# Cross-attention with a squared-ReLU feed-forward: the split of the squares moved from VectorE to GpSimd, the output bias folded into U

## The diff under test

The squares read one factor from PSUM, where the hidden units lie before the ReLU, and no longer both from SBUF. The split of the squares into high and low part goes from DVE to GpSimd, at the places in GpSimd's order that the diff shows. GpSimd no longer adds the output bias to x; an eighth of the bias is added to each head's part of U as it is copied out of PSUM, since the probabilities of a head sum to one. PE's waits that guard the hidden units' bank follow the squares, and PE waits for the last two results before it loads the flag.

```diff
@@ -41,7 +41,7 @@
     return not isinstance(t, int) or 0 <= t < tiles
 
 
-def program(nc, x_p, xt_p, ctx_p, wq_p, wk_p, wv_p, wo_p, bo, wsr_p, ws2, w1, w2, out):
+def program(nc, x_p, xt_p, ctx_p, wq_p, wk_p, wv_p, wo_p, bo_p, wsr_p, ws2, w1, w2, out):
     B, TQ, D = out.shape
     TK = ctx_p.shape[2] // B
     H = wo_p.shape[1]
@@ -89,7 +89,8 @@
         a_lo = sb("a_lo", [P, DCH, B, HK], F32R)
         u_hi = sb("u_hi", [P, B, KC, D], F32R)
         u_lo = sb("u_lo", [P, B, KC, D], F32R)
-        bo_sb = sb("bo_sb", [P, D])
+        bo_sb = sb("bo_sb", [P, DCH])
+        bo_head = sb("bo_head", [P, DCH])
         wsr_sb = sb("wsr_sb", [P, DCH, NL])
         ws1_c = sb("ws1_c", [P, DCH, FE])
         wr_sq = sb("wr_sq", [P, DCH, E])
@@ -108,7 +109,6 @@
 
         x_sb = sb("x_sb", [P, TILES, D])
         xt_sb = sb("xt_sb", [P, TQ // P, DCH, B, P])
-        xb_sb = sb("xb_sb", [P, 2, D])
         x1_sb = sb("x1_sb", [P, TILES, D])
 
         assert TILES == 2 * H and H * D == 2 * H * P
@@ -217,7 +217,7 @@
         exp_done = sem("exp_done")
         recip_ready = sem("recip_ready")
         probs_ready = sem("probs_ready")
-        xb_ready = sem("xb_ready")
+        bo_ready = sem("bo_ready")
         pt_done, g_done = sem("pt_done"), sem("g_done")
         pthi_ready, ptlo_ready = sem("pthi_ready"), sem("ptlo_ready")
         pt_last_done, pthi_last, ptlo_last = sem("pt_last_done"), sem("pthi_last"), sem("ptlo_last")
@@ -332,9 +332,9 @@
             load_x_t(0)
             load_x(0)
             sp.dma_start(wsr_sb[:, :, :], wsr_p).then_inc(wsr_in, 16)
+            sp.dma_start(bo_sb[:, :], bo_p).then_inc(bo_in, 16)
             load_context_weights(wv_sb, wv_p, wv_in, wv_tail_in)
             sp.dma_start(wo_sb[:, :, :], wo_p).then_inc(wo_in, 16)
-            sp.dma_start(bo_sb[:, :], bo.rearrange("(a d) -> a d", a=1).broadcast_to([P, D])).then_inc(bo_in, 16)
             sp.dma_start(ws2_sb[:, :], ws2).then_inc(ws2_in, 16)
             for i in range(1, 4):
                 load_x_t(i)
@@ -497,7 +497,7 @@
 
                 pe.wait_ge(g_ready, t)
                 if not isinstance(t, int) or t >= 2:
-                    pe.wait_ge(relu_done, t - 1)
+                    pe.wait_ge(h2_ready, t - 1)
                 if live(t - 2, TILES):
                     if not isinstance(t, int) or t >= 3:
                         pe.wait_ge(y_ready, t - 2)
@@ -586,7 +586,7 @@
             ffn_rows(LAST - 2, 0, late_row_banks[LAST - 2])
             attention(LAST, 0)
             transposes(LAST + 1, 1)
-            pe.wait_ge(relu_done, LAST - 1)
+            pe.wait_ge(h2_ready, LAST - 1)
             hidden(LAST - 1, g_sb)
             pe.wait_ge(wrsq_ready, 1)
             for c in range(DCH):
@@ -596,7 +596,7 @@
             attention(LAST + 1, 1)
             pe.wait_ge(g_ready, LAST + 1)
             pe.wait_ge(y_ready, LAST - 2)
-            pe.wait_ge(relu_done, LAST)
+            pe.wait_ge(h2_ready, LAST)
             hidden(LAST, g_last)
             transposes_x1(TILES, 0)
             late_rows(LAST - 1)
@@ -606,6 +606,7 @@
             late_rows(LAST)
             late_rows(LAST + 1)
 
+            pe.wait_ge(y_late, 2)
             pe.wait_ge(flag_ready, 1)
             any_open = pe.value_load(flag[0:1, 0:1], min_val=0, max_val=1)
             with pe.If(any_open > 0):
@@ -792,15 +793,18 @@
                 pool.tensor_tensor(rows, rows, recip[:, par, hs].unsqueeze(2).broadcast_to([P, H // 2, TK]),
                                    ALU.mult).then_inc(probs_ready, 1)
 
-            def residual(t, par):
-                pool.tensor_tensor(xb_sb[:, par, :], x_sb[:, t, :], bo_sb[:, :], ALU.add).then_inc(xb_ready, 1)
+            def split_units(t, par):
+                wait_apart(pool, h2_ready, t + 1)
+                pool.tensor_copy(h2_hi[:, par, :], h2[:, par, :]).then_inc(h2hi_ready, 1)
+                wait_apart(pool, h2hi_ready, t + 1)
+                pool.tensor_tensor(h2_lo[:, par, :], h2[:, par, :], h2_hi[:, par, :].bitcast(F32),
+                                   ALU.subtract).then_inc(h2lo_ready, 1)
 
             def step(t, par):
                 normalise(t, par, 0)
                 if live(t + 2, TILES):
                     turned_x(t + 2, par)
                 normalise(t, par, 1)
-                residual(t, par)
 
             pool.memset(ident[:, :], 0.0).then_inc(const_ready, 1)
             pool.memset(pow_neg[:, :], -0.5).then_inc(const_ready, 1)
@@ -825,19 +829,17 @@
             turned_x(3, 1)
             normalise(1, 1, 0)
             normalise(1, 1, 1)
-            pool.wait_ge(bo_in, 16)
-            pool.wait_ge(x_in[0], 16)
-            residual(0, 0)
-            residual(1, 1)
             pool.wait_ge(ws2hi_ready, 1)
             pool.tensor_tensor(ws2_lo[:, :], ws2_sb[:, :], ws2_hi[:, :].bitcast(F32), ALU.subtract).then_inc(ws2lo_ready, 1)
+            split_units(0, 0)
             for i in range(1, 4):
                 pool.wait_ge(xt_in[i], 16)
-                pool.wait_ge(x_in[i], 16)
             with pool.Fori(1, TILES // 2 - 1) as j:
                 step(2 * j, 0)
                 rstd_x(j + 1)
+                split_units(2 * j - 1, 1)
                 step(2 * j + 1, 1)
+                split_units(2 * j, 0)
             def rstd_late(first, end):
                 pool.wait_ge(rvar2_done, end)
                 pool.tensor_tensor(rstd2[:, first:end], rvar2[:, first:end], pow_pos[:, first:end], ALU.pow).then_inc(rstd2_ready, 1)
@@ -849,7 +851,6 @@
 
             step(LAST, 0)
             normalise(LAST + 1, 1, 0)
-            residual(LAST + 1, 1)
             pool.wait_ge(recip_ready, 2 * LAST + 4)
             rows = probs[:, 1, HALF:HALF + 2 * TK].rearrange("p (h k) -> p h k", k=TK)
             pool.tensor_tensor(rows, rows, recip[:, 1, H // 2:H // 2 + 2].unsqueeze(2).broadcast_to([P, 2, TK]),
@@ -935,23 +936,13 @@
             def attended(t, par):
 
                 dve.wait_ge(o_ready, t + 1)
-                dve.wait_ge(xb_ready, t + 1)
                 if not isinstance(t, int) or 2 <= t < LAST:
                     dve.wait_ge(x1_kept, 8 * (t - par))
-                dve.tensor_tensor(x1_of(t, par), o_ps[:, 0:D], xb_sb[:, par, :], ALU.add).then_inc(x1_ready, 1)
+                dve.tensor_tensor(x1_of(t, par), o_ps[:, 0:D], x_sb[:, t, :], ALU.add).then_inc(x1_ready, 1)
 
             def squares(t, par):
                 dve.wait_ge(relu_done, t + 1)
-                dve.tensor_tensor(h2_of(t, par), h_relu[:, par, :], h_relu[:, par, :], ALU.mult).then_inc(h2_ready, 1)
-
-            def hi_of_squares(t, par):
-                wait_apart(dve, h2_ready, t + 1)
-                dve.tensor_copy(h2_hi[:, par, :], h2[:, par, :]).then_inc(h2hi_ready, 1)
-
-            def lo_of_squares(t, par):
-                wait_apart(dve, h2hi_ready, t + 1)
-                dve.tensor_tensor(h2_lo[:, par, :], h2[:, par, :], h2_hi[:, par, :].bitcast(F32),
-                                  ALU.subtract).then_inc(h2lo_ready, 1)
+                dve.tensor_tensor(h2_of(t, par), hidden_units(t), h_relu[:, par, :], ALU.mult).then_inc(h2_ready, 1)
 
             def result(t, par):
 
@@ -989,9 +980,7 @@
                     variance_x(t + ahead, par)
                 rvar_x1(t - 1, 1 - par)
                 squares(t - 1, 1 - par)
-                hi_of_squares(t - 1, 1 - par)
                 attended(t, par)
-                lo_of_squares(t - 1, 1 - par)
                 if last_one:
                     return
                 if live(t - 2, TILES):
@@ -1037,6 +1026,8 @@
             dve.wait_ge(wmean_ready, 1)
             dve.tensor_tensor(ws1_c[:, :, :], wsr_sb[:, :, 0:FE],
                               wmean_bank[:, 0:FE].unsqueeze(1).broadcast_to([P, DCH, FE]), ALU.subtract).then_inc(wsr_ready, 1)
+            dve.wait_ge(bo_in, 16)
+            dve.tensor_scalar(bo_head[:, :], bo_sb[:, :], 1.0 / H, None, ALU.mult).then_inc(bo_ready, 1)
             dve.wait_ge(x_in[0], 16)
             all_stats_x(0, 0)
             maxima(0, 0)
@@ -1050,10 +1041,13 @@
             reciprocals(0, 0, 1)
             maxima(2, 0)
             neg_maxima(2, 0)
+            dve.wait_ge(bo_ready, 1)
             for h in range(H):
                 dve.wait_ge(ut_ready, h + 1)
-                dve.tensor_copy(ut_sb[:, :, :, h * TK:(h + 1) * TK],
-                                once_banks[h % 4][:, 0:DCH * BK].rearrange("p (c b k) -> p c b k", c=DCH, b=B)).then_inc(ut_copied, 1)
+                dve.tensor_tensor(ut_sb[:, :, :, h * TK:(h + 1) * TK],
+                                  once_banks[h % 4][:, 0:DCH * BK].rearrange("p (c b k) -> p c b k", c=DCH, b=B),
+                                  bo_head[:, :].unsqueeze(2).unsqueeze(3).broadcast_to([P, DCH, B, TK]),
+                                  ALU.add).then_inc(ut_copied, 1)
                 if h == 2:
                     reciprocals(1, 1, 0)
                 if h == 5:
@@ -1197,7 +1191,7 @@
```

(2 more changed lines are left out.)

## The program it belongs to

```python
x = x + attention(layernorm(x), context)     # 8 heads of 128, softmax over 77 keys, then @ Wo + bo
n = layernorm(x)
x = x + square(relu(n @ Ws1)) @ Ws2 + routed(n)
# routed: top 2 of 8 experts, their weights passed through trunc
```

## The kernel as it stood

| | us |
|---|---|
| median of 3 runs | 116.83 (116.36 to 117.22) |
| the profiled execution, own time / span | 117.8 / 115.9 |
| PE busy | 108.0 (93%) |
| DVE busy | 93.5 (81%) |
| ACT busy | 83.4 (72%) |
| GpSimd (POOL) busy | 66.2 (57%) |

### Its profile

How to read it: one execution, slowest core, us unless ns; L and a number is a source line. 1 busy time by engine, 2 the same in 40 slices (tenths; PEclk the granted TensorE clock), 3 DMA queues, 4 the chain that set the end, 5 groups by cost and what they waited for, 6 DMA issues and landing times.

```text
span 115.9 us, 3000 instructions
## 1 busy us (share of the span) xinstructions
PE 108.0 (93%) x827; PEld 102.0 (88%) x827; DVE 93.5 (81%) x311; ACT 83.4 (72%) x336; POOL 66.2 (57%) x106
## 2 busy tenths in 40 slices
PE   6995999999999899999999999999999999999920
PEld 6993999899998799999999999999999999999610
DVE  0009888659898899999999999999999999888640
ACT  4005935997938979797977979797977989895310
POOL 2005644865461965776676578758656883469050
PEclk9999999999999999999999999999999999999998
DMA  3899999950000020031005001300500050022240
GB/s 104 260 289 420 423 393 404 409 215 3 0 6 0 0 90 3 6 131 50 0 0 181 0 0 61 120 0 0 181 0 0 0 181 0 3 90 90 104 164 9
DMA packets 6392, 12.72 MB, mean 110 GB/s; under 512 B 624, under 2 KB 3184, under 8 KB 6256
## 3 DMA queue, kind: packets, MB, share of 16 engines
q1 hardware_dynamic: 6096, 12.36, 29.1%
q10 hardware_dynamic: 288, 0.26, 0.7%
HBM read 8.42 MB, written 2.10 MB: 91 GB/s over the span
## 4 chain that ended last, share of the span: by engine, by line
ACT 25%; PE 20%; DVE 19%; issue 19%; POOL 6%; DMA 6%; SPq 1%; ACTq 1%; POOLq 1%; DVEq 1%
ACT probs L664 18%; ACT pt_hi L655 7%; DMA wqt_sb<-in_wq_p 6%; DVE bn L877 4%; DVE pt_lo L927 3%; POOL rstd L843 3%; DVE row_max L894 2%; DVE neg_max L902 2%; PE s_ps L412 2%; DVE mv L881 2%; PE g_ps L426 2%; PE s_ps L413 2%; PE s_ps L414 2%; DVE mv L869 2%; DVE wq_mean L1021 1%
## 5 line engine op out<-in xcount | busy, mean ns | idle before, releaser
L664 ACT ACTIVATE probs<-s_ps,neg_max,rstd 128x77 f32<-128x77 f32 x112 | 45.6, 435 | 8.6 <-DVE neg_max L902 8.6
L792 POOL TENSOR_TENSOR probs<-probs,recip 128x308 f32<-128x308 f32 x27 | 19.2, 709 | 22.3 <-DVE recip L908 22.2
L664 ACT ACTIVATION_READ_ACCUMULATOR probs<-s_ps,neg_max,rstd 128x1 f32 x112 | 25.0, 223 | 0.0
L412 PE MATMUL o_ps<-u_hi,pt_hi 128*128 128x256 f32 (+1 forms) x80 | 23.8, 297 | 0.0
L414 PE MATMUL o_ps<-u_lo,pt_hi 128*128 128x256 f32 (+1 forms) x80 | 22.4, 280 | 0.0
L413 PE MATMUL o_ps<-u_hi,pt_lo 128*128 128x256 f32 (+1 forms) x80 | 22.4, 280 | 0.0
L412 PE MATMUL s_ps<-a_hi,xt_hi 128*128 128x308 f32 x64 | 22.0, 344 | 0.0
L413 PE MATMUL s_ps<-a_hi,xt_lo 128*128 128x308 f32 x64 | 19.5, 304 | 0.0
L414 PE MATMUL s_ps<-a_lo,xt_hi 128*128 128x308 f32 x64 | 19.4, 304 | 0.0
L412 PEld LDWEIGHTS o_ps<-u_hi,pt_hi 128*128 128x128 f32 (+1 forms) x80 | 15.1, 188 | 0.2 <-DVE pt_lo L913 0.2
L413 PEld LDWEIGHTS o_ps<-u_hi,pt_lo 128*128 128x128 f32 (+1 forms) x80 | 15.1, 189 | 0.0
(11 more groups left out here) (171 smaller groups left out, 259.2 us busy)
## 6 DMA issues: line engine op xcount, KB each, us to landing
xt_sb<-in_xt_p SPq DMA_DIRECT2D x4, 512.0 KB, 12.0
x_sb<-in_x_p SPq DMA_DIRECT2D x4, 512.0 KB, 12.9
x_sb<-x_tr SPq DMA_DIRECT2D x7, 256.0 KB, 2.4
out<-y_sb SPq DMA_DIRECT2D x6, 256.0 KB, 2.3
wqt_sb<-in_wq_p SPq DMA_DIRECT2D x4, 256.0 KB, 6.7
wo_sb<-in_wo_p SPq DMA_DIRECT2D x1, 1024.0 KB, 10.4
wk_sb<-in_wk_p SPq DMA_DIRECT2D x1, 512.0 KB, 3.8
wv_sb<-in_wv_p SPq DMA_DIRECT2D x1, 512.0 KB, 8.3
```

The costliest lines, as they stand in the source:

```text
L412: pe.matmul(out_ap, hi, rhs_hi, start=first, stop=False)
L664: e = act.activation(probs_of(t)[:, par, h * TK:(h + 1) * TK], s_ps[:, 2 * par + half, (h - half * H // 2) * TK:(h - half * H // 2 + 1) * TK],
L792: pool.tensor_tensor(rows, rows, recip[:, par, hs].unsqueeze(2).broadcast_to([P, H // 2, TK]), ALU.mult).then_inc(probs_ready, 1)
```

## Timing with the edit

Run time went up by 36.7%.

The changed kernel takes 159.83 us (median of 4 runs, 158.92 to 161.02) against 117.03 us before: the ratio is 1.367, with a 95% interval of 1.354 to 1.380. It is 42.8 us slower.

What follows compares the result with a forecast made beforehand. The prediction took a loop through GpSimd's in-order split to bound the kernel at 8.0 to 8.1 us per tile. Adding 34.8 and 3.2, less 0.7 and 0.3, gave 116.8 + 37.0 = 153.8, about 153 us, range 144 to 161.

Steps and rivals of the forecast that it cites:

- the ring: Loop from GpSimd's split through PE, ACT and DVE's squares back to GpSimd: 8.0 to 8.1 us per tile, 2.9 more.
- the tail: End of the kernel, where the bias addition taken off GpSimd was to save 0.7 us.
- split, half, split of x, half on GpSimd: GpSimd's work in series behind the squares: 0.25 + 0.14 + 0.40, then 0.65, 0.54, 0.73 and 0.71, stated as 3.5 us.
- the squares, and the handoff to GpSimd: Last link before GpSimd's split: 0.3 us for squares from PSUM, with no handoff term.
- Twelve turns: Twelve periods between the squares of tile 0 and of tile 12, adding 34.8 us in all.
- The granted clock stays: PE's clock expected to stay full, as in slices where PE is busy only 5 tenths; no time added.
- the delay before tile 14: Wait before tile 14 is transposed, near the end, adding 3.2 us.
- PE's wait for the last two results ahead of its flag load: PE's flag load at the kernel's end, counted as nothing.
- The bias addition taken from the tail: Bias addition gone at the kernel's end, taking off 0.7 us.
- the quicker squares: DVE's squares with one factor from PSUM, taking off 0.3 us.
- DVE's relief: DVE's saved work, mostly hidden; in the opposite case 0.2 us in 13 tiles and 0.7 in tail: 113.5 us; faster 4%.
- the ring of DVE and ACT: Steady loop from pt_lo to the end of the next pt_hi, said to set the old pace of 5.2 us per tile.

## Looking back

### Why the prediction was right on the ring, and missed the clock and the tail

**The main cause: a wait in the wrong place of an in-order engine.** GpSimd runs its program in order. The change puts the split of tile t, which needs DVE's squares of t, ahead of the normalising of tile t+2. The squares come late in the step of DVE that lies one tile on. GpSimd used to be at the second half of t+2 by then (79.25 us, with the squares at 79.52); now both halves wait, and PE's transposes, ACT's copy, DVE's chain and the next squares wait for them. That makes a closed ring. With the same operations on the same engines and the split placed one tile later in GpSimd's order the kernel took 115.26 us, and with the split back on DVE 115.21 us, against 159.83 us with the change and 117.03 us before.

**The period of the ring was predicted at 8.0 to 8.1 us; at full clock it is 8.12 us.** The prediction added up the operations that would stand in series behind the squares. Link by link, from starts in the trace:

| link | predicted, us | measured, us |
|---|---|---|
| split, half, split of x, half on GpSimd | 3.5 | 3.49 |
| PE's three transposes and the handoff | 0.6 | 0.58 |
| pt_hi on ACT | 0.7 | 0.74 |
| DVE from pt_lo to the squares | 2.9 | 2.82 |
| the squares, and the handoff to GpSimd | 0.3 | 0.49 |

The mechanism and its links are right. The sum was helped by a slip: the stated GpSimd terms add up to 3.42 us, not 3.5, and the whole ring to 7.9, not 8.0 to 8.1. What made it longer in fact is the handoff of about 0.2 us from DVE's squares to GpSimd, for which the prediction had no term. The split, estimated at 0.79 us from that of x, which has twice the columns, takes 0.86 us from start to start. The Trainium skill, "Perfetto Trace Analysis", section "GPSIMD Engine Instruction", advises to time GpSimd by the spacing of starts and not by the reported durations. The trace agrees: the two operations report 0.29 + 0.46 = 0.75 us and take 0.86. A direct test of the series: with GpSimd's split of x (in the changed kernel 1.23 us, 84.77 to 86.00) taken out from behind the wait, a turn fell from 8.12 us to between 6.80 and 6.95, and the kernel took 135.84 us in a single run.

**Twelve turns as the size of the loss: predicted 34.8 us, measured 36.0.** At full clock twelve turns are 12 x 8.12 = 97.4 us; the same twelve tiles took 100.0 - 38.6 = 61.4 us before. This is the bulk of the loss.

**"The granted clock stays" was the step that failed.** It was argued from a slice in which PE was only half busy and kept full clock. In the changed kernel PE waits for GpSimd twice in every turn. The second gap is 1.4 us; the first is 0.6 to 0.8 us in some turns and 1.2 to 1.8 in others. In the six turns in which the first was 1.2 us or more, the clock fell to half as PE made the scores, which lie on the ring; in five of the six with the shorter one it stayed full. In the last turn it fell after gaps of 0.6 and 1.4 us, so the length of the first gap does not decide alone. The twelve turns took 105.9 us and not 97.4, so 8.4 us come from the clock. With seven spare matmuls a tile put into those gaps the clock was 0.999 and the kernel took 152.57 us in a single run, 7.3 us less though PE had more to do. The Trainium skill, "TensorE: Matmul & The Clock Gate", section "A second HAM failure mode: psum-queue depth-cycling", tells of another kernel in which frequent short idles of PE make its clock swing between two levels. The trace shows the same here, with idles of 0.6 to 1.8 us and granted clocks of 1.00 and 0.50.

**That 153 us is near the 152.57 us with the clock kept up is in part luck.** The ring came out 1.2 us longer than its 34.8, the gains counted for the tail and the squares (1.0 us) didn't show, the late flag load gave 2.0 us that weren't counted, and the delay before tile 14 was 2.3 us shorter than counted. Together these leave 2.1 us. And the measured 159.83 us lies inside the stated 144 to 161 us by the width of the range: nothing in the prediction stood for the clock, which it expected to stay.

**PE's wait for the last two results ahead of its flag load, counted as nothing, gives 2.0 us.** Added alone to the kernel before, it makes 115.02 us of 117.01; taken out of the kernel with the split on DVE, it makes 117.13 us of 115.21. The stores at the end land sooner: the span ends 2.2 us behind the issue of the last store and not 4.2.

**The delay before tile 14, for which the prediction added 3.2 us with no terms given, is about 0.9.** From the start of the squares of tile 12 to the first pt_hi of tile 14 it was 1.66 us before and is 2.60 us after. GpSimd has no further x to split there, and the last tiles are transposed and copied in pairs, so ACT starts before the second half is all there.

**The bias addition taken from the tail (0.7 us) and the quicker squares (0.3 us) give nothing that shows.** With the split on DVE, PE's early flag load, and only the bias in U and the squares from PSUM left of the change, the kernel took 117.13 us against 117.01 us, ratio 1.0015 with an interval of 0.9975 to 1.0055. The prediction was right that DVE's relief lies beside the ring of DVE and ACT: with the split on GpSimd one tile later DVE was busy for 81.5 us and not 93.5, and the kernel took 115.26 us, where the kernel before with only the late flag load took 115.02.

The sum, with spans: up to the first split 0.1 us less, twelve turns 36.0 + 8.4, from the last split to the end 1.0 less (14.9 against 15.9 us, with the 2.0 us of the flag load in it), together 43.3 us, the difference of the spans of 159.2 and 115.9 us.

### What to carry to other kernels

Before an operation is moved to an engine with slack, write down where its input is ready in that engine's own order, and what stands behind it: in an in-order engine a wait stops all that follows, and slack doesn't help. If what follows feeds the producer of that input, the period of the loop is the sum round the ring, and placing the operation one tile later took 44.6 us away here without changing any work. When a new wait opens gaps in the matmul engine, look at its clock as well: here half clock cost 8.4 us on top of the gaps. And take a bundled change apart, for the one line that was counted as nothing was the only part that showed a gain.

### What the runs showed of the hardware

- PE's granted clock fell to 0.53 in a stretch in which PE was wholly busy (3.40 of 3.40 us), after gaps of 1.2 and 1.4 us in which it waited. It also fell once after gaps of 0.6 and 1.4 us, and stayed full in five other turns with such gaps. In the kernel with turns of 6.8 to 6.95 us, where the gaps of a turn were 1.1 to 1.2 and 0.2 us (1.8 in the first), the clock stayed at 0.999.
- A value that an engine loads from memory, with the branch behind it, is not free at the end of a kernel: PE's, moved behind the last two results, moved the end by 2.0 us. The Trainium skill, "Runtime: NRT & Kernel Launch", section "Instruction fetch mechanics", says that a taken branch out of the pages at hand makes the engine fetch instructions by DMA. The trace shows a packet of instructions among the last stores, and the last 17 packets of the stores 1.25 us and more behind its start. That it held them up is the likely reading and not shown; no run separates the load from the branch, or shows which branch fetched.
- Two of DVE's operations took twice as long beside some of GpSimd's. Squares with both inputs in SBUF took 0.575 us (median) in the kernel before, where one that started at 99.66 us, with GpSimd idle until 99.77, took 0.27. With one input in PSUM they took 0.272 us, also with GpSimd normalising beside them (at 79.28 us, GpSimd from 79.01 to 79.72). The cast of the squares on DVE took 0.571 us beside GpSimd's bias addition, and 0.227 us in the kernel where that addition is gone. None of this shows in the kernel's time. These rows are of the kernel before, and of the one with the split on DVE:
```profile
L945 DVE TENSOR_TENSOR h<-h_relu x15: 272/575/764, 37.8 to 108.4; 128x128 f32<-128x128 f32 x15
L949 DVE CAST h_hi<-h x13: 542/571/578, 38.6 to 100.0; 128x128 fp32r<-128x128 f32 x13
```
```profile
L935 DVE TENSOR_TENSOR h<-f_ps,h_relu x15: 269/272/292, 37.6 to 108.1; 128x128 f32<-128x128 f32 x15
L939 DVE CAST h_hi<-h x13: 226/227/524, 38.0 to 99.8; 128x128 fp32r<-128x128 f32 x13
```
  The columns are shortest, median and longest time in ns, and the first and last start. The Trainium skill, "SBUF — State Buffer", section "Who interferes with whom", says that the two engines share a pair of ports that one of them holds for a whole instruction while the other is blocked. The medians here agree with that; no run tries one of the two operations alone.
